# Where a graph kernel adds a node's own row: on GpSimd in SBUF, or through TensorE and VectorE

## The chip, the cores and the metric

The kernel runs on one core of one Trainium2 chip. The metric is the device time of one execution in microseconds (us).

## The reference, cut to what matters

Four graph layers follow one another on 100,000 node rows of 128 floats and 25,000 edges sorted by `dst`. The change touches the third, a graph convolution that is applied three times:

```python
def _propagate(h, src_a, dst_a, norm, n):
    return jax.ops.segment_sum(h[src_a] * norm[:, None], dst_a, num_segments=n)
...
src_a = jnp.concatenate([src, loop])      # loop: each node also receives its own row
dst_a = jnp.concatenate([dst, loop])
norm = dinv[src_a] * dinv[dst_a]
...
h = jax.nn.relu(gcn_layer(x, W1, b1))     # gcn_layer(h, W, b) = _propagate(h @ W, ...) + b
h = jax.nn.relu(gcn_layer(h, W2, b2))
h = gcn_layer(h, W3, b3)
```

A node's result is the sum over the edges that end in it, plus its own row ("own row" below), times a weight matrix, plus a bias.

## The kernel before

All edges are walked nine times, in rounds 0 to 8. A round takes them in 25 pairs; a pair is two groups, A (`b` = 0) and B (`b` = 1), of 500 edges each (4 columns `j` of 125 partitions). Because edges are sorted by `dst`, the edges of one node are a run, and a masked prefix scan along the edges sums each run. Each round writes one row per edge into a DRAM table (`table[r]`) and the next gathers from it. Rounds 4, 5 and 6 are the three convolutions. Most edges of a run carry only a part of the sum; only the edge that ends a run has all of it, and only such rows are gathered later.

For each group in rounds 4 to 6 the work is:

- GpSimd (POOL) issues four indirect DMAs that gather 500 source rows into `g_src[b]` (`gather`, L643). It waits until TensorE has read that buffer's last rows (`e_T`).
- SyncE (SP) loads the group's 500 own rows into `g_dst[b]` (`loads`, L303).
- TensorE (PE), in `edge_in`, transposes the gathered rows into PSUM bank `e` (L720, 4 transposes) and then the own rows into bank `r` (4 more, `e_self_T`). Before that it waits until ScalarE has read the last group's result from bank `e` (`e_rdy`).
- VectorE (DVE) scans bank `e` into `run[b]` (L1616), then adds bank `r` to it into `xdT[b]` (L1623, semaphore `self_add`).
- PE, in `edge_out`, multiplies `xdT[b]` by the weights and adds the bias, in bank `e` (L817, L819).
- ScalarE (ACT) scales bank `e` by the column `dv4` into `e_out[b]` (`edge_1`, L1183; every ACT row has the helper's line L1053), and SP stores it.

Beside the edges, in the same bodies, runs a dense chain over all node rows. It is most of the work: `x_to_cols`, `sage`, `x2_to_cols`, `gcn1`, `gcn2`, `gcn3` on PE, with ACT copying each result out of PSUM and DVE doing the statistics and additions. Every engine's order is written out by hand and is the same in each pair. PE in rounds 4 to 6:

```python
gcn3(A); x2_to_cols(A); x_to_cols(A); edge_in(A); gcn1(A); gcn3(B); x2_to_cols(B)
x_to_cols(B); edge_out(A); sage(A); gcn1(B); edge_in(B); gcn2(A); sage(B); gcn2(B); edge_out(B)
```

DVE: `scan(A)`, `u_rows(A)`, `u_rows(B)`, `u_scale(A)`, `z_stats(A)`, `scan(B)`, `x2_rows(A)`, `u_scale(B)`, `z_stats(B)`, `x2_rows(B)`. In it `u_rows` is a scalar_tensor_tensor (L1657), a tensor_tensor (L1660) and the statistics; `x2_rows` is a reciprocal (L1643) and a tensor_tensor (L1645). ACT at the pair's end: `z_rows(B)`, `edge_1(B)`, `relu(B, 2)` (writes `h2T`), `z_root(B)` (writes `z_sd`), and then, of the next pair, `h3_rows(A)`, `x2_cols(A)` (writes `x2T`).

Between two rounds PE does some small layers of the fourth layer's network (`radial`), while the last rows are stored and the first of the next round are gathered.

Of the kernel before, what the change touches and what calls it, by code (L numbers as in the profile page):

```python
# [83 lines left out]
def gnn_kernel(nc, a, out):  # L84
    with ExitStack() as ctx:
# [40 lines left out]
        names = ("srcp1 j1 tile1 cnt sq1 dv1 rcnt deg root dv2 dv4 cnt16 c3 c7 d7 e7 f7 dstf tmpa tmpb own").split()  # L126
# [111 lines left out]
        def flat(t):  # L238
# [163 lines left out]
        def _(sp):  # L402
# [93 lines left out]
            selfs = {3: (0, 1, 2), 4: (3,), 5: (4,), 6: (5,), 7: (6, 3)}  # L496

            def loads(r, k, part):
                for b in range(2):
                    g = 2 * k + b  # L500
                    if part.first:
# [212 lines left out]
        def _(pe):  # L714
# [67 lines left out]
            def body(r, k, part):  # L782
                K = r * PAIRS + k

                def edge_in(b):
# [1129 lines left out]
```

## Time and profile before

| | |
|---|---|
| median of 3 runs | 3982.08 us (3966.83 to 3989.8) |
| the profiled execution | 3975.5 us, span 3973.7 us |
| busy in the span | PE 2819.2 us (71%), DVE 3043.2 (77%), ACT 2079.5 (52%), POOL 2220.7 (56%) |
| instructions | PE 16452, DVE 10179, ACT 5343, POOL 2217 |
| TensorE clock, mean | 0.839 of full speed |

How the rows read. In a timeline a row is: start us, us busy, engine, line and operation, output<-inputs, partitions x elements, xcount (merged repeats); in brackets the idle time ahead of it on its engine and what ended it. A row of stretches is: the stretch, its length, then busy us with (xcount) for PE, PE's weight loads, DVE, ACT and POOL, then the granted TensorE clock, the DMA engines' busy share and GB/s. A row by tile gives the duration in ns as min/median/max and the first and last start. SPq is the SyncE queue, whose rows are DMA issues.

### The profile page before, as it was taken

How to read it: one execution, taken by the hardware profiler on the slowest of the kernel's cores; microseconds unless marked ns; L12 is line 12 of the kernel's file. 1: busy time of each engine (PE TensorE's matmuls, PEld its weight loads, DVE VectorE, ACT ScalarE, POOL GpSimd, SP SyncE). 2: the span in 40 equal slices, each digit the busy share in tenths (PEclk: the TensorE clock that was granted, in tenths of full speed). 3: DMA queues.
4: the chain of work that ended last, by engine and by line, in shares of the span. 5: the costliest groups of instructions: out<-in, count | busy, mean ns of one | idle time of the engine just before them, and what ended most of it. 6: DMA issues, size and time to landing. Idle time of an engine off the chain costs nothing.

```text
span 3973.7 us, 79465 instructions
## 1 busy us (share of the span) xinstructions
PE 2819.2 (71%) x16452; PEld 2195.4 (55%) x16452; DVE 3043.2 (77%) x10179; ACT 2079.5 (52%) x5343; POOL 2220.7 (56%) x2217
## 2 busy tenths in 40 slices
PE   3777768888888862327999899989999323366665
PEld 3666666666566642225677677667776222245454
DVE  6878785777689867875888688867888788676676
ACT  1111115777689951225777687777777555311111
POOL 4777764444356645652555355534554565477776
PEclk9877778999899975557999999999999655677777
DMA  3455447999787779995555455555555566433332
GB/s 98 139 144 139 135 120 156 238 244 238 191 168 157 153 144 175 186 175 139 169 164 163 137 162 166 165 150 149 163 162 154 141 157 155 120 100 97 99 97 79
DMA packets 708371, 604.85 MB, mean 152 GB/s; under 512 B 90945, under 2 KB 579161, under 8 KB 708206
## 3 DMA queue, kind: packets, MB, share of 16 engines
q1 hardware_dynamic: 637886, 461.46, 39.1%
q0 software_dynamic: 70400, 142.50, 21.2%
q14 instruction: 61, 0.50, 0.0%
q8 instruction: 24, 0.39, 0.0%
HBM read 348.97 MB, written 256.46 MB: 152 GB/s over the span
## 4 chain that ended last, share of the span: by engine, by line
DVE 33%; issue 18%; POOL 11%; PE 11%; ACT 10%; DMA 8%; SPq 6%; DVEq 2%; ACTq 1%; POOLq 0%
DVE run L1616 6%; SPq L303 5%; POOL g_src L643 5%; POOL out_dram L698 4%; DVE u_st L1517 4%; DVE v_sb L1660 4%; DMA loc<-table 3%; DVE v_sb L1657 3%; POOL g_dst L643 2%; DVE z_st L1517 2%; PE ps_e L817 2%; ACT e_out L1053 2%; DMA table<-loc 2%; ACT x_out L1053 2%; DVE u_mv L1520 2%
## 5 line engine op out<-in xcount | busy, mean ns | idle before, releaser
L643 POOL DMA_INDIRECT g_src<-table,index_slot_or_local x1000 | 992.3, 992 | 919.9 <-PE ps_e L720 530.8
L643 POOL DMA_INDIRECT g_src<-table,index_slot_or_zero x600 | 611.0, 1018 | 594.1 <-PE ps_e L720 220.0
L1616 DVE TENSOR_TENSOR_SCAN run<-mask,run,ps_e 128x500 f32<-128x500 f32 (+1 forms) x250 | 313.2, 1253 | 233.1 <-PE ps_e L720 205.1
L1053 ACT ACTIVATE x_out<-v_sb,u_nb,u_rs 125x128 f32<-125x128 f32 x1000 | 413.0, 502 | 0.0
L725 PE MATMUL ps_r<-ident,run 128*125 128x128 f32 x400 | 95.0, 376 | 345.5 <-DVE run L1616 343.6
L867 PE MATMUL ps_h<-x2T,w_gcn 128*128 128x500 f32 x500 | 262.7, 607 | 57.5 <-ACT x2T L1053 56.0
L731 PEld LDWEIGHTS ps_h<-w_gcn,h2T 128*125 128x125 f32 x2000 | 257.8, 190 | 68.3 <-issue 63.5
L725 PEld LDWEIGHTS ps_r<-ident,run 128*125 128x125 f32 x400 | 72.1, 254 | 401.2 <-DVE run L1616 399.2
L720 PE MATMUL ps_e<-ident,g_src 125*128 125x125 f32 x1200 | 217.2, 312 | 106.4 <-DMA g_src<-table,index_slot_or_local 78.1
L876 PE MATMUL ps_h<-h1T,w_gcn 128*128 128x500 f32 x500 | 258.4, 598 | 26.7 <-ACT h1T L1053 26.7
L731 PEld LDWEIGHTS ps_z<-w_sage_self,xT 128*125 128x125 f32 x2000 | 251.0, 188 | 37.2 <-issue 34.5
L731 PE MATMUL ps_h<-w_gcn,h2T 128*125 128x128 f32 x2000 | 266.2, 277 | 4.3 <-issue 3.6
L643 POOL DMA_INDIRECT g_src<-in_x_dram,index_src x200 | 209.6, 1048 | 103.4 <-issue 57.3
L720 PEld LDWEIGHTS ps_e<-ident,g_src 125*128 125x128 f32 x1200 | 160.9, 162 | 186.6 <-issue 82.5
L731 PE MATMUL ps_z<-w_sage_self,xT 128*125 128x128 f32 x2000 | 260.7, 273 | 0.0
L643 POOL DMA_INDIRECT g_dst<-in_x_dram,index_dst x200 | 205.8, 1029 | 60.9 <-issue 59.7
L698 POOL DMA_INDIRECT out_dram<-e_out,index_out_row x200 | 198.3, 991 | 68.8 <-issue 60.0
L1517 DVE BATCH_NORM_STATS2 z_st<-z_sb 125x6 f32<-125x128 f32 x1000 | 218.0, 280 | 22.3 <-ACT z_sb L1053 22.0
L1053 ACT ACTIVATE h2T<-ps_h,b_col 128x500 f32<-128x500 f32 x250 | 171.5, 686 | 119.8 <-PE ps_h L876 118.5
L1517 DVE BATCH_NORM_STATS2 u_st<-v_sb 125x6 f32<-125x128 f32 x1000 | 218.1, 281 | 8.5
L1053 ACT ACTIVATE e_out<-ps_e,col_dv 125x128 f32<-125x128 f32 x600 | 171.0, 368 | 60.3 <-PE ps_e L819 58.6
L817 PEld LDWEIGHTS ps_e<-w_gcn,xdT 128*125 128x125 f32 x1200 | 142.7, 187 | 93.2 <-DVE xdT L1623 92.4
(285 smaller groups left out, 7455.5 us busy)
## 6 DMA issues: line engine op xcount, KB each, us to landing
table<-e_out SPq DMA_DIRECT2D x400, 224.0 KB
g_dst<-table SPq DMA_DIRECT2D x300, 224.0 KB
x_in<-in_x_dram SPq DMA_DIRECT2D x200, 224.0 KB
out_dram<-x_out SPq DMA_DIRECT2D x200, 224.0 KB
table<-loc SPq DMA_DIRECT2D x150, 224.0 KB
loc<-table SPq DMA_DIRECT2D x150, 224.0 KB
g_src<-table,index_slot_or_local POOLq DMA_INDIRECT x1000
work<-in_dst_ext_dram SPq DMA_DIRECT2D x50, 250.5 KB
```

Source lines behind the costliest of these rows:

```text
L303: eng.dma_start(dst[lo:hi], src[lo:hi]).then_inc(sm, 16)
L643: pool.indirect_dma_start(out=dst[:, j, :], out_offset=None, in_=src, in_offset=bass.IndirectOffsetOnAxis(ap=index[:, j:j + 1], axis=0)).t ...
L698: pool.indirect_dma_start(out=out, out_offset=bass.IndirectOffsetOnAxis(ap=target[:, j:j + 1], axis=0), in_=e_out_all[b][:, j, :], in_offs ...
L720: i = nc.tensor.transpose(ps[bank][:, j * P:(j + 1) * P], src(j), ident[0:P, 0:P])
L725: i = nc.tensor.transpose(rows(bank)[:, j, :], src[:, j * P:(j + 1) * P], ident[:, :])
L731: i = mm(rows(bank)[:, j, :], lhs[:, j * P:(j + 1) * P], w, start=(j == 0 if bias is not None else True), stop=bias is None, skip_group_ch ...
L817: mm(rows(bank)[:, j, :], run_self[b][:, j * P:(j + 1) * P], w_gcn[r - 4][:, :], start=j == 0, stop=False, skip_group_check=True)
L867: mm(ps["h1"][:, 0:C], w_gcn[0][:, :], x2T[b][:, :], start=True, stop=True).then_inc(s["h1_ps"], 1)
L876: mm(ps["h2"][:, 0:C], w_gcn[1][:, :], h1T[b][:, :], start=True, stop=True).then_inc(s["h2_ps"], 1)
L1053: return nc.scalar.activation(out_, in_, func, bias=bias, scale=scale)
L1517: q.inc(v.bn_stats(sts[:, j, :], x[:, j, :]))
L1616: v.tensor_tensor_scan(run[b][:, :], mask[:, bass.ds(g * C, C)], ps[e_bank(r, b)][:, 0:C], run[1 - b][:, C - 1:C], ALU.mult, ALU.add).then ...
```

## The change

- For rounds 4 to 6, GpSimd adds the own rows to the gathered rows in SBUF (`add_own`, one tensor_tensor of 125x512 f32 a group), and PE transposes the sum. The 4 transposes of own rows and the DVE addition L1623 go; `edge_out` multiplies `run[b]` itself.
- An edge's own row is `table[r - 1]` at the edge's own place. It is now added to every row of a run ahead of the scan, so for the sum at the run's end to hold it once, the rows of edges that end no run are made zero when they are written: the ACT scale column is `dv4e` (`dv4` times `ends`) in rounds 4 and 5, and `c3` of round 3 is multiplied by `ends` too.
- Buffers alternate by pair: even pairs gather into `g_src` and load own rows into `g_dst`, odd pairs use `e1` and `e2`. The gather of pair k waits for the transposes of pair k - 2, before it was k - 1.
- On POOL the order becomes: gather (k, A), add (k - 1, B), gather (k, B), add (k, A).
- Group B gets PSUM bank `r` for itself, and group A keeps bank `e`.

```diff
         def e_bank(r, b):
-            if r in (1, 2):
+            if r in (1, 2, 4, 5, 6):
                 return "r" if b else "e"
...
+                    if r in (4, 5, 6):
+                        if not isinstance(k, int) or k >= 2:
+                            wait(sp, "own_sum", 2 * (r - 4) * PAIRS + g - 4, sep=True)
+                        transfer(sp, own_in[part.odd][b][:, :, :], edge_rows(table[r - 1], g), got_own[part.odd][b])
...
+            def add_own(r, k, b):
+                q = k % 2
+                nth = k // 2 + 1 + (r - 4) * ((PAIRS + 1) // 2, PAIRS // 2)[q]
+                pool.wait_ge(got_own[q][b], LOAD * nth)
+                pool.wait_ge(got_sum[q][b], 16 * J * nth)
+                pool.tensor_tensor(sum_in[q][b][:, :, :], sum_in[q][b][:, :, :], own_in[q][b][:, :, :], ALU.add
+                                   ).then_inc(s["own_sum"], 1)
...
+                    elif r in (4, 5, 6):
+                        if k >= 2:
+                            wait(pool, "e_T", G + b - 4)
+                        gather(sum_all[q][b], table[r - 1], column(index, g), got_sum[q][b])
+                        if b:
+                            add_own(r, k, 0)
+                        elif k:
+                            add_own(r, k - 1, 1)
...
-                    wait_dma(pe, got_src[b], K + 1, 16 * J)
-                    to_cols(e_bank(r, b), lambda j: g_src[b][:, j, :]).then_inc(s["e_T"], 1)
                     if r in (4, 5, 6):
-                        wait_dma(pe, got_self[b], 3 * PAIRS + (r - 4) * PAIRS + k + 1, LOAD)
-                        to_cols(r_bank(r, b), lambda j: self_in[0][b][:, j, :]).then_inc(s["e_self_T"], 1)
+                        buf = sum_in[part.odd]
+                        wait(pe, "own_sum", 2 * (K - 4 * PAIRS) + b)
...
-                        wait(pe, "self_add", 2 * (K - 4 * PAIRS) + b)
+                        wait(pe, "scan", G)
...
-                            mm(rows(bank)[:, j, :], run_self[b][:, j * P:(j + 1) * P], w_gcn[r - 4][:, :],
+                            mm(rows(bank)[:, j, :], run[b][:, j * P:(j + 1) * P], w_gcn[r - 4][:, :],
...
-                        by_col(e_out[b], rows(e_bank(r, b)), "dv4", g, ACT.Relu if r < 6 else ACT.Copy
+                        by_col(e_out[b], rows(e_bank(r, b)), "dv4e" if r < 6 else "dv4", g,
...
-                    if r in (4, 5, 6):
-                        q = 2 * (K - 4 * PAIRS) + b
-                        wait(dve, "scan", G)
-                        wait(dve, "e_self_T", q)
-                        v.tensor_tensor(run_self[b][:, :], ps[r_bank(r, b)][:, 0:C], run[b][:, :], ALU.add
-                                        ).then_inc(s["self_add"], 1)
```

PE's program inside round 4's loop, from `gcn1(B)` to `edge_out(B)`, before (a final _0 or _1 in a buffer's name is the group):

```order
L867 MATMUL ps_h1<-x2T_1,w_gcn0 128x500
L280 REGISTER_ALU
L720 MATMUL ps_e<-ident,g_src_1 128x125 x4
L720 MATMUL ps_r<-ident,g_dst_1 128x125 x4
L876 MATMUL ps_h2<-h1T_0,w_gcn1 128x500
L280 REGISTER_ALU
L731 MATMUL ps_z<-w_sage_self,xT_1 125x128 x4
L734 MATMUL ps_z<-b_wide0,pick3 125x512
L876 MATMUL ps_h2<-h1T_1,w_gcn1 128x500
L280 REGISTER_ALU
L817 MATMUL ps_e<-w_gcn0,xdT_1 125x128 x4
```

The same place in the changed kernel, in an odd pair:

```order
L896 MATMUL ps_h1<-x2T_1,w_gcn0 128x500
L285 REGISTER_ALU
L747 MATMUL ps_r<-ident,e1_1 128x125 x4
L905 MATMUL ps_h2<-h1T_0,w_gcn1 128x500
L285 REGISTER_ALU
L758 MATMUL ps_z<-w_sage_self,xT_1 125x128 x4
L761 MATMUL ps_z<-b_wide0,pick3 125x512
L905 MATMUL ps_h2<-h1T_1,w_gcn1 128x500
L285 REGISTER_ALU
L846 MATMUL ps_r<-w_gcn0,run_1 125x128 x4
```

Nothing else changed its place: the four transposes of `g_dst_1` are gone, and group B stands in bank `r` throughout.

POOL at the start of round 4, before (one row stands for the first of four gathers, with what it waits for):

```order
L643 DMA g_src_1<-table3,index_slot_or_local 128x128 [waits e_T]
L643 DMA g_src_1<-table3,index_slot_or_local 128x128 x3
L643 DMA g_src_0<-table3,index_slot_or_local 128x128 [waits e_T]
L643 DMA g_src_0<-table3,index_slot_or_local 128x128 x3
L643 DMA g_src_1<-table3,index_slot_or_local 128x128 [waits e_T]
```

And in the changed kernel, from the second group on:

```order
L651 DMA g_src_1<-table3,index_slot_or_local 128x128 x4
L665 TENSOR_TENSOR g_src_0<-g_src_0,g_dst_0 125x512 [waits got_sum0_0,got_own0_0]
L651 DMA e1_0<-table3,index_slot_or_local 128x128 x4
L665 TENSOR_TENSOR g_src_1<-g_src_1,g_dst_1 125x512 [waits got_sum0_1,got_own0_1]
L651 DMA e1_1<-table3,index_slot_or_local 128x128 x4
L665 TENSOR_TENSOR e1_0<-e1_0,e2_0 125x512 [waits got_sum1_0,got_own1_0]
L651 DMA g_src_0<-table3,index_slot_or_local 128x128 [waits e_T]
L651 DMA g_src_0<-table3,index_slot_or_local 128x128 x3
L665 TENSOR_TENSOR e1_1<-e1_1,e2_1 125x512 [waits got_sum1_1,got_own1_1]
L651 DMA g_src_1<-table3,index_slot_or_local 128x128 [waits e_T]
```

An addition now stands between every two groups of gathers, and it waits for two DMAs: the gather of the group before, and SP's load of its own rows.

## Rows read from the trace of the kernel before

**Rows 1.** The page's first line.

```profile
span 3973.7 us, 79465 instructions
```

**Rows 2.** Busy time in one pair of round 4.

```profile
1929.32:1944.96 15.64, 14.24 (x96) 10.99 (x94) 13.39 (x49) 12.35 (x33) 8.10 (x8) 1.00 0.58 164
```

**Rows 3.** Timeline of POOL, round 5: gather of A of pairs 1 and 24.

```profile
2272.15 0.94 POOL L643 DMA_INDIRECT g_src<-table,index_slot_or_local  x1 [15.68 <-PE ps_e L720]
...
2632.10 1.24 POOL L643 DMA_INDIRECT g_src<-table,index_slot_or_local  x1 [3.27 <-PE ps_e L720]
```

**Rows 4.** Timeline of PE, one pair of round 4.

```profile
1945.52 1.08 PE L867 MATMUL ps_h<-x2T,w_gcn 128*128 128x500 f32 x2 [0.35 <-ACT x2T L1053]
...
1951.66 0.65 PE L720 MATMUL ps_e<-ident,g_src 125*128 125x125 f32 x4
1952.14 0.59 PE L720 MATMUL ps_r<-ident,g_dst 125*128 125x125 f32 x4
1952.57 1.01 PE L876 MATMUL ps_h<-h1T,w_gcn 128*128 128x500 f32 x2
...
1955.00 1.08 PE L876 MATMUL ps_h<-h1T,w_gcn 128*128 128x500 f32 x2 [0.34 <-ACT h1T L1053]
1956.51 1.14 PE L817 MATMUL ps_e<-w_gcn,xdT 128*125 128x128 f32 x8 [0.44 <-DVE xdT L1623]
...
1961.02 1.08 PE L867 MATMUL ps_h<-x2T,w_gcn 128*128 128x500 f32 x2 [0.35 <-ACT x2T L1053]
```

**Rows 5.** Timeline of ACT, the same pair's end.

```profile
1958.02 1.14 ACT L1053 ACTIVATE e_out<-ps_e,col_dv 125x128 f32<-125x128 f32 x4 [0.79 <-PE ps_e L819]
...
1959.60 0.32 ACT L1053 ACTIVATE z_sd<-z_mv,eps_col 125x4 f32<-125x4 f32 x1
...
1960.26 0.61 ACT L1053 ACTIVATE x2T<-ps_x2T 128x500 f32<-128x500 f32 x1
```

**Rows 6.** Timeline of DVE, the same pair.

```profile
1945.36 1.25 DVE L1616 TENSOR_TENSOR_SCAN run<-mask,run,ps_e 128x500 f32<-128x500 f32 x1
1946.73 0.68 DVE L1623 TENSOR_TENSOR xdT<-ps_r,run 128x500 f32<-128x500 f32 x1
1947.33 0.68 DVE L1657 SCALAR_TENSOR_TENSOR v_sb<-h_sb 125x512 f32<-125x512 f32 x1
...
1950.05 0.67 DVE L1657 SCALAR_TENSOR_TENSOR v_sb<-h_sb 125x512 f32<-125x512 f32 x1
...
1954.40 1.25 DVE L1616 TENSOR_TENSOR_SCAN run<-mask,run,ps_e 128x500 f32<-128x500 f32 x1
...
1956.37 0.17 DVE L1643 RECIPROCAL z_rs<-z_sd 125x4 f32<-125x4 f32 x1
```

**Rows 7.** Timeline of DVE in round 2: a scan without the addition.

```profile
999.88 1.25 DVE L1616 TENSOR_TENSOR_SCAN run<-mask,run,ps_e 128x500 f32<-128x500 f32 x1 [1.21 <-PE ps_e L720]
1001.05 0.67 DVE L1657 SCALAR_TENSOR_TENSOR v_sb<-loc 125x512 f32<-125x512 f32 x1
```

**Rows 8.** Timeline of POOL, round 4: two gathers of group A.

```profile
1945.02 1.25 POOL L643 DMA_INDIRECT g_src<-table,index_slot_or_local  x1 [3.18 <-PE ps_e L720]
1946.57 0.94 POOL L643 DMA_INDIRECT g_src<-table,index_slot_or_local  x1 [0.30 <-issue]
```

**Rows 9.** Timeline of POOL at the start: computing instructions.

```profile
3.29 0.53 POOL L628 IOTA col_own<- 125x200 f32 x1
...
4.16 0.29 POOL L636 TENSOR_SCALAR_AFFINE_SELECT ident<-ident 128x128 f32<-128x128 f32 x1 [0.17 <-POOL lane_i L633]
```

**Rows 10.** By tile: DVE's two-input addition in `x2_rows`, round 4.

```profile
L1645 DVE TENSOR_TENSOR x<-z_sb,z_rs x45: 691/691/693, 1882.3 to 2225.5; 125x512 f32<-125x512 f32 x45
```

**Rows 11.** Timeline of SP's queue: own rows of A's next group.

```profile
1951.23 0.85 SPq L303 DMA_DIRECT2D g_dst<-table  x2
```

**Rows 12.** Timelines at the start of round 5: POOL's first gather, PE's first `edge_in`.

```profile
2246.79 0.94 POOL L643 DMA_INDIRECT g_src<-table,index_slot_or_local  x1 [24.23 <-issue]
...
2270.83 1.04 PE L720 MATMUL ps_e<-ident,g_src 125*128 125x125 f32 x4
```

More of the change, by code:

```diff
@@ L125, in gnn_kernel @@
         src_i, dst_i, slot_or_zero, slot_or_local, out_row = (t[0:P, :] for t in index_of.values())
-        names = ("srcp1 j1 tile1 cnt sq1 dv1 rcnt deg root dv2 dv4 cnt16 c3 c7 d7 e7 f7 dstf tmpa tmpb own").split()
+        names = ("srcp1 j1 tile1 cnt sq1 dv1 rcnt deg root dv2 dv4 cnt16 c3 c7 d7 e7 f7 dstf tmpa tmpb own ends dv4e").split()
         col = {n: sb(f"col_{n}", [P, T]) for n in names}
@@ L199, in gnn_kernel @@
         xdT = pair_of("xdT", [128, C])
-        run_self = xdT
         self_in = [g_dst, loc[1], loc[2]]
-        e1 = pair_of("e1", [P, J, D])
+        e1_all = pair_of("e1", [128, J, D])
+        e1 = [t[0:P] for t in e1_all]
         e2 = pair_of("e2", [P, J, D])
@@ L246, in gnn_kernel @@
             "u_step z_step z_step2 u_step2 u_var u_std u_scl x_out_rdy loc1_ps loc1_sb loc2_ps loc2_sb v_rdy "
-            "e_T e_self_T e_dT_sb scan self_add e_rows e_mean e_ps_free e_var e_std e_rdy e_shift e_w e_vv "
+            "e_T e_dT_sb scan own_sum e_rows e_mean e_ps_free e_var e_std e_rdy e_shift e_w e_vv "
             "step0 step3 step7 step8 root_T root_cut root_put root_in lane_set diag "
@@ L258, in gnn_kernel @@
         put_e = pair_sem("put_e")
+        got_own = [pair_sem(f"got_own{q}") for q in range(2)]
+        got_sum = [pair_sem(f"got_sum{q}") for q in range(2)]
+        sum_all = [g_src_all, e1_all]
+        sum_in = [g_src, e1]
+        own_in = [g_dst, e2]
         put_xs = pair_sem("put_xs")
@@ L512, in loads @@
                             wait(sp, "e_w", 2 * g - 3, sep=True)
-                        elif r != 4 or not isinstance(k, int) or k:
-                            wait(sp, "e_self_T", 2 * (r - 4) * PAIRS + g - 2, sep=True)
                         for i, t in enumerate(selfs[r]):
@@ L663, in body @@
                         gather(g_dst_all[b], a["x"], column("dst", g), got_dst[b])
+                    elif r in (4, 5, 6):
[6 more added lines that the diff above has]
+                            add_own(r, k - 1, 1)
+                        if k == PAIRS - 1 and b:
+                            add_own(r, k, 1)
                     else:
@@ L1356, in _ @@
             st.inc(v.tensor_tensor(col["tmpa"][:, :], dst_i[:, :], next_i[:, :], ALU.not_equal))
+            st.inc(v.tensor_tensor(col["ends"][:, :], dst_i[:, :], next_i[:, :], ALU.not_equal))
             st.inc(v.tensor_scalar(centre_i[:, :], centre_i[:, :], NB - 1, None, ALU.bitwise_and))
@@ L1507, in late_columns @@
                 st.wait()
-                st.inc(v.tensor_scalar(col["c3"][:, :], col["c3"][:, :], 0.25, None, ALU.mult))
+                st.inc(v.tensor_tensor(col["dv4e"][:, :], col["dv4"][:, :], col["ends"][:, :], ALU.mult))
+                st.inc(v.scalar_tensor_tensor(out=col["c3"][:, :], in0=col["c3"][:, :], scalar=0.25,
+                                              in1=col["ends"][:, :], op0=ALU.mult, op1=ALU.mult))
                 st.inc(v.tensor_scalar(col["e7"][:, :], col["e7"][:, :], (1 - ALPHA) ** 2, None, ALU.mult))
```

14 lines of the change are left out of this document (10 added, 4 removed).

## The prediction

> **What bounds the kernel now.** The page's first line gives the span, 3973.7 us [rows 1]. The change works in rounds 4 to 6 alone, so I looked at the stretches of the span first and then at one pair of round 4. There PE is busy 14.24 of 15.64 us at full clock (1.00, the 2.4 GHz level), DVE 13.39, ACT 12.35 and POOL 8.10 [rows 2]. No engine is full and none is far from it, so the chain of waits inside a pair must be read. The pair takes 15.65 us on average: from the gather of pair 1 to that of pair 24 of round 5 there are 23 pairs in 359.95 us [rows 3]. Rounds 4 to 6 have 75 pairs, some 1174 us.
>
> I lay the pair out from PE's `gcn1(A)`, at 1945.52, as zero; the next one starts at 15.50 [rows 4]. PE starts `edge_in(B)` at 6.14 and `gcn2(A)` at 7.05 [rows 4]. From there the order of the chain is PE, ACT, PE: `gcn2(B)` waits for `h1T`, which ACT writes behind `h2T(A)`, and comes 2.43 later, at 9.48. Then PE waits 0.44 for DVE's `xdT` and starts `edge_out(B)` at 10.99 [rows 4]. ACT starts `e_out(B)` 1.51 later, then `h2T`, `z_sd` 1.58 behind the start of `e_out` and `x2T` 2.24 behind it, and `gcn1(A)` of the next pair starts 3.00 behind it [rows 4, 5]. DVE runs beside this: scan A at -0.16, scan B at 8.88, and then z statistics until `z_sd(B)` lets it on [rows 6]. So three engines are tied in one loop, whose parts are 7.05 + 2.43 + 1.51 + 1.51 + 3.00 = 15.50.
>
> **What each part of the change does.**
>
> *PE's transposes of own rows* (600 in all). The four of group B take from 1952.14 to 1952.57, 0.43 us [rows 4]; group A's, just ahead of `gcn1(A)`, lie under the wait for ACT's `x2T` (0.35 idle is shown there [rows 4]) and shorten nothing. So 0.43 goes from the first part.
>
> *Bank `r` for group B.* `edge_in(B)` no longer waits for `e_out(A)`. In this pair no idle time is shown there, but the first transposes take 0.65 where group B's own rows take 0.59 [rows 4], so they came late; I take 0.15, an estimate. First part: 7.05 - 0.43 - 0.15 = 6.47.
>
> *DVE's addition.* With it, the next instruction starts 1.97 behind a scan, in both groups [rows 6]; without it, in round 2, 1.17 [rows 7]. So 0.80 a group, 1.60 a pair. Scan B now starts at -0.16 + 9.04 - 0.80 = 8.08 and ends at 9.33.
>
> *`edge_out(B)` on `run`.* `gcn2(B)` starts at 6.47 + 2.43 = 8.90; its record is 1.08 long and the next matmul may start in its last 0.15, at about 9.83. The scan has ended by 9.33, so PE doesn't wait, with 0.50 to spare. Third part: 0.93 in place of 1.51.
>
> Sum: 6.47 + 2.43 + 0.93 + 1.51 + 3.00 = 14.34 us against 15.50, a gain of 1.16 a pair. For 75 pairs: 87 us. A lower bound of the pair is PE's own work, 14.24 - 2 x 0.43 = 13.4 [rows 2, 4]; it isn't reached, since the waits for `h1T` and `x2T` stay.
>
> *GpSimd's additions* (150). The trace has none. From below: DVE's own two-input instruction on 512 elements, 0.69 [rows 10]. From the rows of computing instructions on POOL: 128 elements in 0.29 and 200 in 0.53, 2.3 to 2.7 ns an element, 1.2 to 1.4 for 512 [rows 9]; from above twice the first, 2.3, if two inputs cost twice. I take 1.2, by the row that also reads and writes SBUF, and 0.30 of issue as between gathers [rows 8]. The Trainium skill (GPSIMD Engine Reference, Performance versus the Vector engine) has 4497 ns for 2048 f32 elements, by which an estimate for 512 is 1.12 us. POOL's pair is then 8.10 + 8 x 0.30 [rows 2, 8] + 2 x 1.5 = 13.5 us, under 14.34. At 0.69 it is 12.5, at 2.3 it is 15.7. The cover is POOL's idle time, 7.5 of 15.64 now, of which 0.8 is left.
>
> *The waits ahead of an addition.* Behind the waiting addition all later gathers are queued on POOL. The gather it waits for was issued four gathers (5 us) earlier, so that wait is short. The own rows: SP issues those of A's next group at 5.71 [rows 11], and its place in SP's order isn't moved. So the addition can start at about 8 to 9, and PE wants its result in the next pair's `edge_in(A)`, which stands just ahead of the next zero, at about 13.4. The doubled buffers let the gather of pair k start a pair earlier, so a delay here is not handed to PE unless it exceeds 3 us. I cost it at nothing.
>
> *Start of a round.* PE now needs two gathers and an addition ahead of its first `edge_in`: 8 x 1.25 + 1.5 = 11.5 us behind 2246.79, 2258.3. PE comes there at 2270.83, because of `radial` [rows 12]. Hidden, with 12 us to spare; without `radial` it would cost 6.5 us a round.
>
> *New columns* `ends`, `dv4e`: two instructions on 125x200 in the preparation, under 1 us. ACT's and SP's counts don't change.
>
> *DVE against GpSimd.* POOL's gather takes 0.94, but the one that starts at 1945.02, while DVE is in a two-input addition on SBUF, takes 1.25 [rows 8]. DVE's 45 such additions take 691 to 693 ns, never longer [rows 10]. So the two engines do meet, and there POOL gives way and DVE doesn't; but a gather reads only a column of indices, and an addition reads two whole tiles. From below DVE loses nothing, a gain of 1.16. From above each addition holds DVE off while it lasts. DVE has six two-input instructions a pair (L1657, L1660 and L1645, twice each), 6 x 0.69 = 4.1 of 14.3 us, in four clusters. If an addition of 1.2 us falls anywhere, each cluster's start lies in it with a chance of 1.2/14.3 and waits 0.6 on average: 0.2 an addition, 0.4 a pair, some of it covered by the 0.50 to spare ahead of `edge_out(B)`. I take 0.16 off, a gain of 1.0. The Trainium skill (SBUF — State Buffer, Who interferes with whom) says that a DVE instruction with two SBUF inputs contends with a GpSimd instruction that reads SBUF, and that whichever starts first holds the other off for its whole length. The trace agrees for one side and can't show the other. By that rule the end from above holds, and rival 3 is its worst case.
>
> 75 x 1.0 = 75 us less than the profiled execution's 3975.5 gives 3900.5. That execution lies 0.17% under the median, 3982.08, so it needs no correction. **Forecast: 3900 us.**
>
> **Rivals.**
>
> 1. *POOL becomes the bound, or DVE is held off half the time.* If an addition with its issue costs 2.1 instead of 1.5, POOL's pair is 10.5 + 4.2 = 14.7, and each two-input DVE instruction makes POOL wait up to 1.4 more (L1657 and L1660 stand together). For it: POOL would have 0.8 to spare only, and the gather that took 1.25 in place of 0.94 shows that it does yield. Against it: 2.1 is far above both rows. A pair of 14.9 to 15.4: a gain of 0.25 to 0.75, 19 to 56 us, 3920 to 3957. Chance 0.20.
> 2. *No gain.* POOL's additions cost 2.3 and its pair is 15.7, as now; or the loop closes by another wait. Within 20 us of 3975. Chance 0.08.
> 3. *Slower: additions lock DVE out for their whole length.* POOL's phase is fixed by the gathers and own rows, so it isn't random: an addition may meet the same cluster in every pair. If both do, just behind the start, DVE loses 2 x 1.2 = 2.4 a pair, less 0.50 to spare: 1.9 against the gain of 1.16, 0.75 x 75 = 56 us slower, 4031. It decides from 1.66 us lost on DVE a pair. For it: scan A ends at about 1.1 and `u_rows(A)` follows at once, and group B's addition, four gathers (5.2) and its own length behind A's at 8 to 9, comes at 14.7 to 15.7, which is that moment. Against it: DVE's records were never stretched, and A's addition at 8 to 9 lies under scan B, which has one SBUF input. Chance 0.10.
> 4. *More than computed.* The loop loosens further, towards PE's 13.4: a pair of 14.1 or less, 116 us or more, 3859 or less. Chance 0.05.
>
> The likeliest, a gain of 0.75 to 1.5 a pair (3863 to 3919), has 0.57.
>
> **How the numbers follow.** The range 3860 to 3950 takes the likeliest and most of rival 1 (to a gain of 0.35 a pair), and leaves out 0.05 + 0.08 + 0.10 less a little; it holds 0.8. A change of 0.5% (20 us) is about what a measurement can tell from none. Faster by more: 0.57 + 0.05 + 0.19 = 0.81; within: 0.09; slower: 0.10.
>
> **What would show it in the profile after.** No rows of L1623, and 600 fewer transposes into bank `r` from `g_dst`. 150 POOL tensor_tensors, 1.1 to 1.4 us each. The pair at 14.3 to 14.6; PE's `edge_out(B)` without a wait for DVE; PE idle ahead of `gcn1(A)` longer, about 0.8 to 0.9, and DVE idle ahead of `z_rs` about 1.4. POOL idle 0.5 to 1 us a pair; if that is gone, rival 1 holds. L1657, L1660 or L1645 longer than 0.69 would show that GpSimd holds DVE off; each 0.1 us a pair beyond the 0.50 costs 7.5 us. Rounds 0 to 3, 7 and 8 as before, to 2 us each. The forecast is wrong if the additions take over 2 us, if one meets the same DVE cluster in every pair, or if PE waits for `own_sum`.

## The result, and the profile after

The changed kernel takes 3935.93 us (median of 4, 3928.6 to 3941.16) against 3979.06 us for the kernel before on the same chip: a ratio of 0.9909, 95% interval 0.9888 to 0.993. It is 43 us faster where 75 to 79 were forecast; the time lies in the range of 3860 to 3950, but the gain is little more than half of the forecast.

The page's first line after the change, which answers to [rows 1]:

```profile
span 3930.4 us, 78142 instructions
```

The profiled execution took 3932.16 us, 43.3 less than the 3975.5 of the one before. The row of `edge_out`'s bias matmul (L819 before, L848 after) stands once in every group of rounds 4 to 6, so it cuts the span into parts. By engine, line and tile (count; shortest, median, longest in ns; first and last start), before:

```profile
L819 PE MATMUL ps_e<-length,early x150: 381/381/382, 1856.3 to 3081.4; 76*125 76x512 bf16 x150
```

and after, where each group has its own bank:

```profile
L848 PE MATMUL ps_e<-length,early x75: 381/382/383, 1844.5 to 3023.4; 76*125 76x512 bf16 x75
L848 PE MATMUL ps_r<-length,early x75: 381/381/382, 1852.2 to 3030.2; 76*125 76x512 bf16 x75
```

From the first to the last it takes 1225.1 us before and 1185.7 after, 39.4 less. Ahead of it 11.8 are gone, behind it 7.9 have come; the first of these rows lies between 1844 and 1891 us in the kernels below, whose code ahead of round 4 differs by the new columns at most, so I give the parts outside no cause. In what follows the pair is the measure: the time from the fourth to the fiftieth such row of a round, by 23, as a mean over three rounds. In round 4 after the change those two rows, from the timeline of PE (start, length), are:

```profile
1866.47 0.38 PE L848 MATMUL ps_r<-length,early 76*125 76x512 bf16 x1
...
2211.57 0.38 PE L848 MATMUL ps_r<-length,early 76*125 76x512 bf16 x1
```

345.10 / 23 = 15.00 us. Over the three rounds it is 15.09 after and 15.66 before: 0.58 less, where 1.0 was forecast. (Pairs are printed to two decimals and their differences taken from three, so a difference may be 0.01 off the printed ones.)

The groups of costliest instructions in rounds 4 to 6 (1840 to 3060 us; busy time, mean ns, idle time ahead and what ended it) show where it went:

```profile
L1684 DVE SCALAR_TENSOR_TENSOR v_sb<-h_sb 125x512 f32<-125x512 f32 x154 | 166.1, 1079 | 2.8 <-ACT h_sb L1082 2.8
L1672 DVE TENSOR_TENSOR x<-z_sb,z_rs 125x512 f32<-125x512 f32 x150 | 130.0, 867 | 5.2
L1687 DVE TENSOR_TENSOR v_sb<-v_sb,x 125x512 f32<-125x512 f32 x154 | 118.1, 767 | 5.3
L665 POOL TENSOR_TENSOR g_src<-g_src,g_dst 125x512 f32<-125x512 f32 x76 | 96.9, 1275 | 88.0 <-DMA g_dst<-table 84.6 <-DMA g_src<-table,index_slot_or_local 2.9
L665 POOL TENSOR_TENSOR e<-e 125x512 f32<-125x512 f32 x72 | 93.3, 1296 | 97.2 <-DMA e<-table 96.6
L846 PE MATMUL ps_r<-w_gcn,run 128*125 128x128 f32 x600 | 84.0, 283 | 49.6 <-DVE run L1649 49.6
```

Undisturbed the three DVE rows take 668, 692 and 692 ns (the first experiment below; [rows 10] has `x2_rows` before). They are now 1079, 867 and 767: 0.411 x 154 + 0.175 x 150 + 0.075 x 154 = 101 us of stretching, 1.35 a pair. POOL isn't the bound: ahead of its additions it idles 185 us, 2.5 a pair, nearly all of it until own rows have landed (`g_dst<-table`, `e<-table`). And PE still waits for DVE ahead of `edge_out(B)`, 49.6 us, now for scan B.

One pair, which answers to [rows 4], [rows 6] and [rows 8]. PE's timeline:

```profile
1945.77 1.08 PE L896 MATMUL ps_h<-x2T,w_gcn 128*128 128x500 f32 x2 [0.78 <-ACT x2T L1082]
...
1951.66 0.59 PE L747 MATMUL ps_r<-ident,e 125*128 125x125 f32 x4
1952.09 1.01 PE L905 MATMUL ps_h<-h1T,w_gcn 128*128 128x500 f32 x2
...
1954.52 1.08 PE L905 MATMUL ps_h<-h1T,w_gcn 128*128 128x500 f32 x2 [0.34 <-ACT h1T L1082]
1956.19 1.14 PE L846 MATMUL ps_r<-w_gcn,run 128*125 128x128 f32 x8 [0.59 <-DVE run L1649]
...
1960.70 1.08 PE L896 MATMUL ps_h<-x2T,w_gcn 128*128 128x500 f32 x2 [0.78 <-ACT x2T L1082]
```

DVE's:

```profile
1945.80 1.25 DVE L1649 TENSOR_TENSOR_SCAN run<-mask,run,ps_e 128x500 f32<-128x500 f32 x1
1946.97 1.51 DVE L1684 SCALAR_TENSOR_TENSOR v_sb<-h_sb 125x512 f32<-125x512 f32 x1
...
1954.88 1.25 DVE L1649 TENSOR_TENSOR_SCAN run<-mask,run,ps_r 128x500 f32<-128x500 f32 x1
...
1956.24 1.38 DVE L1672 TENSOR_TENSOR x<-z_sb,z_rs 125x512 f32<-125x512 f32 x1
```

POOL's:

```profile
1946.63 1.28 POOL L665 TENSOR_TENSOR e<-e 125x512 f32<-125x512 f32 x1
...
1955.80 1.27 POOL L665 TENSOR_TENSOR g_src<-g_src,g_dst 125x512 f32<-125x512 f32 x1 [2.56 <-DMA g_dst<-table]
```

Group B's addition runs from 1946.63 to 1947.91. DVE's `u_rows(A)`, released by the scan in the middle of it, ends at 1948.48, 0.57 behind the addition's end: it did nearly all its work afterwards. Group A's addition runs from 1955.80 to 1957.07, and `x2_rows`, which starts in it, ends at 1957.62, 0.55 behind it. SP issues A's own rows at 1951.71 (0.48 later than in [rows 11]), they land some four microseconds later, and that landing starts A's addition; four gathers on comes B's. So the meeting isn't chance: in 76 passes `u_rows(A)` is stretched in 60 (the mean of those at L1684 is 1.84 us), and `x2_rows` in 54, always the one that A's addition meets (mean 1.17).

### The profile page after: what moved, and what is told of

It is laid out like the page before. It is cut to its first block, busy times and chain, and to the rows that moved or that the text cites. A ratio compares the mean times of both kernels' runs of the same rounds, so it can differ in the third digit from the quotient of the medians.

```text
span 3930.4 us, 78142 instructions
## 1 busy us (share of the span) xinstructions
PE 2753.6 (70%) x15852; PEld 2140.7 (54%) x15852; DVE 3046.3 (78%) x10031; ACT 2089.7 (53%) x5343; POOL 2444.1 (62%) x2367
## 3 DMA queue, kind: packets, MB, share of 16 engines
q1 hardware_dynamic: 637886, 461.46, 40.7%
## 4 chain that ended last, share of the span: by engine, by line
DVE 32%; issue 19%; PE 12%; POOL 12%; ACT 10%; DMA 7%; SPq 5%; DVEq 2%; ACTq 1%; POOLq 0%
POOL g_src L651 6%; DVE v_sb L1684 5%; SPq L308 4%; DVE v_sb L1687 4%; DVE u_st L1550 4%; POOL g_dst L651 3%; DVE run L1649 3%; DMA loc<-table 3%; POOL out_dram L725 3%; DVE z_st L1550 2%; ACT e_out L1082 2%; PE ps_h L758 2%; ACT x_out L1082 2%; DVE u_mv L1553 2%; DMA table<-loc 2%
## 5 line engine op out<-in xcount | busy, mean ns | idle before, releaser
L651 POOL DMA_INDIRECT g_src<-table,index_slot_or_local x712 | 717.7, 1008 | 397.7 <-issue 212.8
L1649 DVE TENSOR_TENSOR_SCAN run<-mask,run,ps_e 128x500 f32<-128x500 f32 (+1 forms) x175 | 219.2, 1252 | 237.3 <-PE ps_e L747 210.4
L651 POOL DMA_INDIRECT e<-table,index_slot_or_local x288 | 302.3, 1050 | 76.9 <-issue 72.8
L747 PE MATMUL ps_e<-ident,g_src 125*128 125x125 f32 x756 | 144.5, 326 | 93.2 <-DMA g_src<-table,index_slot_or_local 82.6
L1672 DVE TENSOR_TENSOR x<-z_sb,z_rs 125x512 f32<-125x512 f32 x250 | 199.4, 798 | 8.6
L1684 DVE SCALAR_TENSOR_TENSOR v_sb<-h_sb 125x512 f32<-125x512 f32 x200 | 196.8, 984 | 2.8 <-ACT h_sb L1082 2.8
L1082 ACT ACTIVATE h2T<-ps_h,b_col 128x500 f32<-128x500 f32 x250 | 171.5, 686 | 42.2 <-PE ps_h L905 39.4
```

Of the source, the lines that this page charges most:

```text
L651: pool.indirect_dma_start(out=dst[:, j, :], out_offset=None, in_=src, in_offset=bass.IndirectOffsetOnAxis(ap=index[:, j:j + 1], axis=0)).t ...
L1082: return nc.scalar.activation(out_, in_, func, bias=bias, scale=scale)
L1649: v.tensor_tensor_scan(run[b][:, :], mask[:, bass.ds(g * C, C)], ps[e_bank(r, b)][:, 0:C], run[1 - b][:, C - 1:C], ALU.mult, ALU.add).then ...
L1672: v.tensor_tensor(x2[part.parity][b][:, :, :], z_sb[b][:, :, :], bc(z_rs[b][:, :]), ALU.mult).then_inc(s["x2_rdy"], 1)
L1684: v.scalar_tensor_tensor(out=flat(v_sb[b]), in0=h3, scalar=SLOPE, in1=h3, op0=ALU.mult, op1=ALU.max).then_inc(s["h3_used"], 1)
```

## Experiments

All run with the kernel before on the same chip. "Pair" is the mean defined above, "DVE" the means in ns of the scalar_tensor_tensor of u (L1684), the addition of u (L1687) and `x2_rows` (L1672) between 20 us after the first and 10 us before the last of those rows of rounds 4 to 6 (so for the change they differ a little from the groups above).

| kernel | median us | ratio to before [95%] | pair us | DVE ns |
|---|---|---|---|---|
| before | | 1 | 15.66 | 676 / 692 / 692 |
| the change | 3935.93 | 0.9909 [0.9888, 0.993] | 15.09 | 1100 / 772 / 865 |
| tiny addition | 3886.17 | 0.9773 [0.9742, 0.9804] | 14.12 | 668 / 692 / 692 |
| write only | 3877.88 | 0.9757 [0.9719, 0.9794] | 14.12 | 669 / 692 / 692 |
| one more wait | 3867.28 | 0.9748 [0.969, 0.9806] | 14.23 | 676 / 699 / 708 |
| before, no own rows | 3878.72 | 0.9728 [0.9678, 0.9778] | 14.11 | 667 / 692 / 692 |
| own rows early | 3995.02 | 0.9974 [0.9956, 0.9993] | 15.52 | 1155 / 718 / 743 |
| own rows early, wait | 3893.0 | 0.9743 [0.9697, 0.9789] | 14.15 | 682 / 691 / 704 |
| half addition | 3920.66 | 0.9826 [0.978, 0.9872] | 14.52 | 732 / 861 / 771 |
| wait, one bank | 3907.63 | 0.9765 [0.9718, 0.9812] | 14.21 | 674 / 692 / 715 |
| before, transposes only | 3903.09 | 0.9819 [0.9783, 0.9856] | 14.53 | 667 / 692 / 692 |
| before, addition only | 3958.7 | 0.9958 [0.9941, 0.9975] | 15.45 | 675 / 692 / 692 |
| copy for addition | 3905.77 | 0.9804 [0.9786, 0.9822] | 14.38 | 695 / 826 / 725 |

They ran on several chips, on which the kernel before took 3975.11 to 4005.59 us (the last for own rows early, with and without the wait, half addition, and wait with one bank). So kernels are compared by ratio and pair, not by median.

### Does the addition itself hold DVE off?

Tiny addition, with the same waits and gathers:

```diff
-pool.tensor_tensor(sum_in[q][b][:, :, :], sum_in[q][b][:, :, :], own_in[q][b][:, :, :], ALU.add
+pool.tensor_tensor(sum_in[q][b][:, 0, 0:8], sum_in[q][b][:, 0, 0:8], own_in[q][b][:, 0, 0:8], ALU.add
```

> The changed kernel, but each GpSimd addition takes 8 elements a partition instead of 512; the rest of the own rows is left out of the sums. Everything else (loads, waits, order, banks) stands. In the changed kernel L1684, L1687 and L1672 take 1079, 767 and 867 ns on average in rounds 4 to 6 instead of 670 to 692, about 100 us in 75 pairs, and the pair is about 15.1 us. Theory A (the additions hold DVE off while they last): those three go back to 0.67 to 0.69 us, the pair comes to 14.3 to 14.5 us, and the kernel is 40 to 60 us faster than the changed one, 3875 to 3900. Theory B (the loop closes by another wait than I laid out, and DVE's longer records only fill idle time): DVE's records shrink but the pair stays at 15.0 or more, under 10 us of gain.

Measured: the stretching is gone and the pair is 14.12. The additions cost 0.96 us a pair (15.09 against 14.12), 72 us, where the prediction took 0.16. It also shows what the rest of the change gives: 15.66 - 14.12 = 1.54, more than the 1.16 of the sum, and more than the expectation had, whose pair was 14.3 to 14.5. PE's pair, in the timeline of this kernel:

```profile
1946.66 1.08 PE L896 MATMUL ps_h<-x2T,w_gcn 128*128 128x500 f32 x2 [0.92 <-ACT x2T L1082]
...
1952.98 1.01 PE L905 MATMUL ps_h<-h1T,w_gcn 128*128 128x500 f32 x2
...
1955.41 1.08 PE L905 MATMUL ps_h<-h1T,w_gcn 128*128 128x500 f32 x2 [0.34 <-ACT h1T L1082]
1956.33 1.04 PE L846 MATMUL ps_r<-w_gcn,run 128*125 128x128 f32 x8
...
1960.74 1.08 PE L896 MATMUL ps_h<-x2T,w_gcn 128*128 128x500 f32 x2 [0.78 <-ACT x2T L1082]
```

`edge_out(B)` comes 0.92 behind `gcn2(B)`, without a wait.

Write only: three memsets of the same tile size in place of the addition, together at least as long.

```diff
...
+for i in range(2):
+    pool.memset(loc[i][b][:, :, :], 0.0).then_inc(s["filled"], 1)
+pool.memset(loc[2][b][:, :, :], 0.0).then_inc(s["own_sum"], 1)
```

> The changed kernel, but in place of each addition GpSimd writes zeros into three tiles of 512 elements a partition (about 0.49 us each by the memsets at the program's start, 1.3 to 1.5 in all, so at least the addition's length); it reads nothing from SBUF, and the own rows are left out of the sums. It keeps the time that the addition takes on GpSimd and drops its two reads. Theory A1 (it is the reads that hold DVE off): DVE's two-input records stay at 0.67 to 0.69 us, the pair is 14.3 to 14.6 us, the time that of the tiny addition to 10 us. Theory A2 (any GpSimd instruction on SBUF holds it off): DVE's records are as long as in the changed kernel or longer, the time 3930 or more. Theory C (GpSimd's own time paces the loop): about 3930 although DVE's records are short.

Measured, in the groups from 1900 to 2200 us: the memsets last 0.54 each, 1.6 a group, longer than an addition, and DVE doesn't notice.

```profile
L670 POOL MEMSET loc<- 125x512 f32 x86 | 43.0, 535 | 23.7 <-DMA g_dst<-table 12.1 <-DMA e<-table 11.6
L1689 DVE SCALAR_TENSOR_TENSOR v_sb<-h_sb 125x512 f32<-125x512 f32 x42 | 28.1, 669 | 0.0
```

Its pair is 14.12, as with the tiny addition. So it isn't POOL's occupied time, nor its writes, but its reads.

Copy: one input in place of two, and written to a tile that nobody reads.

```diff
-pool.tensor_tensor(sum_in[q][b][:, :, :], sum_in[q][b][:, :, :], own_in[q][b][:, :, :], ALU.add
...
+pool.tensor_copy(loc[0][b][:, :, :], sum_in[q][b][:, :, :]
```

> The changed kernel, with GpSimd's addition left out and in its place, behind the same waits, a copy of the gathered rows (one SBUF input, 125x512) to a tile that nobody reads. It asks whether it takes GpSimd two inputs to hold VectorE off, or one. Theory R (any reading of SBUF by a computing instruction does it, for as long as it lasts): VectorE's two-input instructions are stretched again, in proportion to the copy's length; with a copy of about 0.9 us a pair takes 14.5 to 14.9 us, 3895 to 3925 us. Rival (only two-input instructions meet): 667, 692 and 692 ns as with the tiny addition, 14.1 us a pair, 3875 to 3890 us.

Measured: the copies last 0.61 us where nothing holds them, and up to 1.17. From 1900 to 2200 us:

```profile
L1689 DVE TENSOR_TENSOR v_sb<-v_sb,x 125x512 f32<-125x512 f32 x42 | 35.1, 836 | 1.4
L668 POOL COPY loc<-e 125x512 f32<-125x512 f32 x22 | 16.7, 761 | 28.0 <-DMA e<-table 23.4 <-DMA e<-table,index_slot_or_local 4.6
```

One read is enough: the pair is 14.38, 0.26 over the tiny addition. The expectation, which guessed a copy of 0.9 us, had 14.5 to 14.9; at 0.61 the effect is there and smaller.

Half addition: two of four chunks, the other half left out.

```diff
-pool.tensor_tensor(sum_in[q][b][:, :, :], sum_in[q][b][:, :, :], own_in[q][b][:, :, :], ALU.add
+pool.tensor_tensor(sum_in[q][b][:, 0:2, :], sum_in[q][b][:, 0:2, :], own_in[q][b][:, 0:2, :], ALU.add
```

> The changed kernel, with GpSimd adding own rows in two of the four chunks of each group only (the other half of the addition is left out), so that one addition takes about 0.7 us instead of 1.27. Theory (VectorE is held off for as long as an addition lasts): the cost falls in proportion, from 0.96 us a pair (15.08 against 14.12) to some 0.5; a pair of 14.6 us, 3895 to 3915 us. Rival (each meeting costs a fixed amount, whatever the addition's length): 15.0 us a pair, 3925 to 3940 us. Second rival (a shorter addition misses the moment): 14.2 us, 3870 to 3885.

Measured: 14.52, 0.40 over the tiny addition where the whole one costs 0.96; 14.6 was expected. Neither rival, a fixed cost of each meeting (15.0) or a miss (14.2), holds: the cost falls with the length, and the stretched row is now another (L1687 861 ns): a shorter addition meets another instruction, but meets one.

### What sets the moment?

Own rows early: SP asks for each group's own rows one pair sooner.

```diff
-wait(sp, "own_sum", 2 * (r - 4) * PAIRS + g - 4, sep=True)
-transfer(sp, own_in[part.odd][b][:, :, :], edge_rows(table[r - 1], g), got_own[part.odd][b])
...
+wait(sp, "own_sum", 2 * (r - 4) * PAIRS + g - 2, sep=True)
+transfer(sp, own_in[1 - part.odd][b][:, :, :], edge_rows(table[r - 1], g + 2), got_own[1 - part.odd][b])
```

> The changed kernel, with each group's own rows asked for one pair earlier. Theory (the additions meet the rows of u because group A's addition waits for its own rows, which holds POOL in step with VectorE): that wait, 84.6 us in 36 places after the change, goes; POOL runs ahead, and group B's addition, four gathers behind A's, starts at another moment of VectorE's pair. The mean of the scalar_tensor_tensor of u falls from 1079 ns towards 668 if that moment is free (then 3870 to 3890 us), or another two-input instruction takes the stretch (then 3900 to 3940). Rival (the moment has nothing to do with the own rows): the stretches stay on the same two instructions with the same means, and the time stays at 3936 within 0.5%.

Measured: the wait for own rows went, as expected, and the kernel came to within 0.3% of before, a pair of 15.52. Neither forecast had that: I had looked at the three large instructions only. POOL's timeline:

```profile
1941.07 0.94 POOL L655 DMA_INDIRECT g_src<-table,index_slot_or_local  x1 [0.30 <-issue]
1942.04 1.28 POOL L669 TENSOR_TENSOR e<-e 125x512 f32<-125x512 f32 x1
1945.03 0.96 POOL L655 DMA_INDIRECT g_src<-table,index_slot_or_local  x1 [1.72 <-PE ps_r L751]
...
1949.74 1.29 POOL L669 TENSOR_TENSOR g_src<-g_src,g_dst 125x512 f32<-125x512 f32 x1
1952.90 0.96 POOL L655 DMA_INDIRECT e<-table,index_slot_or_local  x1 [1.87 <-PE ps_e L751]
```

and DVE's:

```profile
1941.98 1.89 DVE L1688 SCALAR_TENSOR_TENSOR v_sb<-h_sb 125x512 f32<-125x512 f32 x1
...
1948.93 0.69 DVE L1676 TENSOR_TENSOR x<-z_sb,z_rs 125x512 f32<-125x512 f32 x1
...
1949.75 1.31 DVE L1704 SCALAR_TENSOR_TENSOR u_nb<-u_mv,u_rs 125x4 f32<-125x4 f32 x1
```

POOL now waits for PE's transposes, which free the gather's buffer, and holds step with the pair through them. Its two additions meet two other instructions: the second scalar_tensor_tensor of u, and the one on 125x4 that ACT's output needs, 1.31 us in place of 0.16. Behind the latter stand the statistics of z, `z_sd` and ACT's `x2T`, and PE's wait for that grows from 0.78 to 1.53:

```profile
1954.16 1.08 PE L900 MATMUL ps_h<-x2T,w_gcn 128*128 128x500 f32 x2 [1.53 <-ACT x2T L1086]
```

From 1900 to 3000 us the small instruction has a mean of 620 ns where it had 161, 0.92 us a pair; with the three large ones, 1.13, DVE loses some 2.05 a pair, and the loop 15.52 - 14.12, some 1.39.

One more wait: the change, with group B's addition held until DVE is through the rows of u of group A.

```diff
                         elif k:
+                            if k >= 2:
+                                wait(pool, "v_rdy", 2 * (CHAIN[r] * PAIRS + k - 1 - 2))
                             add_own(r, k - 1, 1)
```

> The changed kernel, complete, with one wait more: group B's addition on GpSimd waits until DVE has finished u_rows(A)'s two-input instructions of the same pair (v_rdy). In the changed kernel that addition starts at 0.8 to 1.3 us behind the start of scan A and so meets L1684 of group A (records of 1.5 and 2.0 us); here it starts at about 2.7 us, in DVE's statistics, which last 1.3 us, as long as the addition. GpSimd waits 1.9 to 2.6 us a pair for own rows, so it has the time. Theory A: L1684's mean falls from 1.08 to at most 0.8 us, the pair to 14.5 to 14.8, the kernel to 3890 to 3915. If the phase isn't what decides (theory B or C): no change, 3925 to 3945.

Measured: in the groups from 1840 to 3060 us,

```profile
L1674 DVE TENSOR_TENSOR x<-z_sb,z_rs 125x512 f32<-125x512 f32 x150 | 106.1, 707 | 5.2
L1686 DVE SCALAR_TENSOR_TENSOR v_sb<-h_sb 125x512 f32<-125x512 f32 x154 | 104.8, 680 | 2.8 <-ACT h_sb L1084 2.8
L665 POOL TENSOR_TENSOR e<-e 125x512 f32<-125x512 f32 x72 | 95.6, 1328 | 94.0 <-DMA e<-table 53.3 <-DVE v_sb L1689 40.7
L848 PE MATMUL ps_r<-w_gcn,run 128*125 128x128 f32 x600 | 78.0, 273 | 0.8 <-DVE run L1651 0.8
```

The additions are as many and no shorter (of the 76 instructions at each place three at most are stretched still); only their moment differs. POOL waits 40.7 us in all for DVE (only in odd pairs, whose tile is `e`; in even ones its gathers end just late enough by themselves), the pair is 14.23, shorter than the 14.5 to 14.8 expected, and the wait of PE's matmuls ahead of `edge_out(B)` falls from 49.6 us to 0.8. The 125x4 instruction is still met, in 61 passes (mean 1.08 us); here DVE idles a little later anyway (0.49 for `z_sd`), and the pair is 0.11 over the tiny addition's. This complete kernel beats both others: 2.5% faster than before where the change is 0.9% faster.

Own rows early together with such a wait (on v of the other pair's group B):

```diff
+if k >= 2:
+    wait(pool, "v_rdy", 2 * (CHAIN[r] * PAIRS + k - 2 - 2) + 1)
```

> Own rows one pair earlier, and group B's addition waits for v of the other pair's group B, so that it starts just behind the rows of u. Theory: both additions then lie where VectorE works on statistics and on the scan; its three two-input instructions stay within 2% of 668, 692 and 692 ns, a pair takes 14.1 to 14.3 us, and the time is 3860 to 3880 us, as with the one wait alone (3867). Rival (POOL is nearly full and any wait on it costs): a pair of 14.6 us or more, 3900 us or more.

Measured: pair 14.15, ratio 0.9743, the same as with the one wait within the intervals. Against the early rows alone, 15.52, the wait takes 1.37 us off every pair. The time, 3893.0, lies over the 3860 to 3880 expected because the kernel before, too, took 4005.59 on that chip. From 1900 to 2200 us POOL is busy 222.75 us in 205 instructions, and beside the issue ahead of its gathers it still waits some 18 us for PE's transposes and 7 for DVE: it is near to full, not full.

### What do the parts of the change give without contention?

The kernel before without own rows (neither transposed nor added, one bank), and then each half alone: the transposes kept and DVE's addition left out, and the addition kept (of whatever bank r holds) with the transposes left out.

> The kernel before, with the own rows' transposes and the DVE addition dropped in rounds 4 to 6 (the own rows are still loaded and waited for, but left out of the sums); one PSUM bank for both groups, gathers as before. It measures what those two parts are worth with no GpSimd work at all. By my layout of the pair: 0.43 from the transposes and 0.58 from the addition ahead of edge_out(B), so 1.0 us a pair, 75 us, 3900 to 3910. If the layout was too generous (another chain takes over at once), a gain of 20 to 40 us: then the gain that was missing in the changed kernel was never there.

```diff
-wait(pe, "self_add", 2 * (K - 4 * PAIRS) + b)
+wait(pe, "scan", G)
...
-v.tensor_tensor(run_self[b][:, :], ps[r_bank(r, b)][:, 0:C], run[b][:, :], ALU.add
```

> The kernel before, with VectorE's addition of own rows in rounds 4 to 6 left out; TensorE still transposes them into bank r, and nobody reads them. It splits the 1.54 us a pair that go when own rows go altogether (15.66 to 14.12). Theory S (the prediction's sum): without the addition the last part shrinks by 0.58 and the transposes keep their 0.43, so a pair takes 15.1 us and the kernel some 42 us less than before. Theory V (VectorE's two additions of 0.80 were what held the loop, and the transposes lay beside it): 14.1 to 14.2 us a pair, some 115 us less than before.

```diff
-to_cols(r_bank(r, b), lambda j: self_in[0][b][:, j, :]).then_inc(s["e_self_T"], 1)
...
-wait(dve, "e_self_T", q)
```

> The kernel before, with the transposes of own rows in rounds 4 to 6 left out; VectorE still adds bank r, as it stands, to its scan. Theory S: 0.43 of TensorE's time goes, of which the wait for VectorE's addition gives back most: 15.2 to 15.5 us a pair, 10 to 35 us less than before. Theory V: the transposes lay beside the loop: 15.6 us a pair, within 0.3% of before.

Measured pairs: 15.66 with both, 14.53 without the addition, 15.45 without the transposes, 14.11 without either. Taken away first, DVE's additions are worth 1.13, where the sum had 0.58, and the transposes then 0.42, which is the 0.43 of the sum; in the other order the transposes are worth 0.22 and the additions 1.34. So the two terms have no price each apart from the other; only their sum, 1.56, has one (the first of these expectations had 1.0). For the additions both theories were wrong (a pair of 15.1, or of 14.1 to 14.2); for the transposes theory S holds (15.2 to 15.5). The trace of before shows the loop that I had not counted. DVE, at the same pair's start and end:

```profile
1944.54 0.18 DVE L1643 RECIPROCAL z_rs<-z_sd 125x4 f32<-125x4 f32 x1 [1.20 <-ACT z_sd L1053]
...
1960.04 0.18 DVE L1643 RECIPROCAL z_rs<-z_sd 125x4 f32<-125x4 f32 x1 [1.20 <-ACT z_sd L1053]
```

Between the two it has no idle time worth showing until the statistics that end at 1958.84, and from 1944.54 over both scans and both additions to `edge_out(B)`, `e_out(B)` and `z_sd(B)` the chain comes back to the next `z_rs`. Both additions, 1.60, stand on this loop, not only the wait at its end. That 1.13 of them come back, and then 0.42 from the transposes, fits PE's chain taking over at 14.53; this last step is argued, not shown. A second part is in the view of waits; PE before, from 1880 to 2960 us (total, times, longest):

```profile
PE ps_e L817 <- DVE xdT L1623: 29.4, 63, 0.8
...
PE ps_e L720 <- ACT e_out L1053: 10.8, 32, 0.4
```

The second row is `edge_in(B)` waiting for `e_out(A)` to leave bank `e`. With the transposes kept and one bank, and DVE's addition gone, it is:

```profile
PE ps_e L720 <- ACT e_out L1053: 0.8, 2, 0.4
```

So `e_out(A)` was late because DVE was.

One bank for both groups, in the kernel with one more wait:

```diff
-            if r in (1, 2, 4, 5, 6):
+            if r in (1, 2):
                 return "r" if b else "e"
```

> The kernel with group B's addition behind the rows of u of group A, but with both groups' edge rows in one PSUM bank again. The prediction gave the bank of its own 0.15 us a pair: then a pair takes 14.38 us instead of 14.23, and the time is 3878 us against 3867. Rival (the bank is worth nothing once the own transposes are gone, as the kernel before without own rows suggests, whose pair takes 14.11 us with one bank): 14.2 us a pair, 3867 us within 0.3%. Third (the transposes of group B wait for VectorE's scan of A to have read the bank, 1.2 us): 14.8 us a pair or more, 3910.

Measured: 14.21 against 14.23. The bank of its own gives nothing here, as the rival had it.

## Why the prediction was wrong

**The step that failed** is the price of DVE against GpSimd: 0.16 us a pair was taken, 0.96 measured (the change against the tiny addition). The prediction had the mechanism, its upper bound ("each addition holds DVE off while it lasts") and even the moment (rival 3 has group B's addition "comes at 14.7 to 15.7, which is that moment"), and then averaged over all phases (the moments within a pair at which an addition can start), though it had itself worked out the one that holds. In the layout the sentence that fails by it is "The scan has ended by 9.33": scan B runs from 9.11 to 10.36, since `u_rows(A)` took 0.84 longer and scan A started at 0.03 instead of -0.16. So `edge_out(B)` comes 1.67 behind `gcn2(B)` instead of 0.93, 0.74 more, while the first part is 0.15 shorter than computed. That is the whole difference in this pair:

6.32 + 2.43 + 1.67 + 1.51 + 3.00 = 14.93, against 6.47 + 2.43 + 0.93 + 1.51 + 3.00 = 14.34.

In the runs the DVE instruction does nearly all its work behind the addition (0.55 to 0.57 us of it), one input read by GpSimd is enough, and memsets are harmless. That fits what the Trainium skill states (SBUF — State Buffer, Who interferes with whom): a DVE instruction with two SBUF inputs contends with a GpSimd instruction that reads SBUF, for the other's whole length, and a write-only one doesn't. The prediction gave that rule the end of a range, since the trace of before couldn't show it.

**The sum of the rest was too small**, 1.16 against 1.54, and hid a part of the error: 0.80 too little was taken off and 0.38 too little put in. With its own 1.16 and the measured 0.96 the prediction would have had a gain of 0.20 a pair, 15 us, and a time outside its range; that the time lies inside is luck to that extent. The 0.38, by the tiny addition's kernel: 0.16 because the pair laid out was 15.50 and the average 15.66; 0.15 in the first part (6.32, not 6.47), 0.10 between `edge_out(B)` and `e_out(B)` (1.41, not 1.51) and 0.01 ahead of it, less 0.04 because the pair read there, 14.08, is under its average. Term by term:

- *Transposes 0.43*: 0.42 once DVE's addition is gone, as in the change; 0.22 while it stands.
- *Bank `r`, 0.15*: wrong cause. It gives nothing (14.21 with one bank, 14.23 with two); the wait that it was to remove came from DVE's addition.
- *DVE's addition*: 0.80 a group was right, but its worth in the loop is 1.13 or more, not 0.58: before the change DVE is busy nearly without a gap from `x2_rows` over both scans to `edge_out(B)`, so two additions lengthened that stretch. The prediction counted only the part of the chain at its end.
- *0.50 to spare ahead of `edge_out(B)`*: near. DVE lost 1.35 a pair and the loop 0.96, so 0.39 was covered.
- *Six two-input instructions a pair*: the one on 125x4, twice a pair, has two SBUF inputs as well and was left out. In the change its mean is 0.20 in place of 0.16, with own rows early 0.62.
- *GpSimd's addition 1.2*: 1.27. *POOL's pair 13.5*: it is not the bound, with 2.5 us idle a pair; that part of rival 1 didn't come.
- *The wait for own rows, at nothing*: it costs POOL 181 us, PE nothing directly. But it sets the phase (without it, in the kernel with own rows early, the additions meet other instructions), and so it does cost.
- *Start of a round hidden*: no run separates it. The gaps between rounds are 37.8 and 36.3 before, 38.1 and 42.4 after, 37.3 and 31.6 with one more wait.

**The rivals.** Rival 3 (slower, locked out for whole lengths) is the true mechanism at part of its strength: 1.35 us of DVE time a pair, not 2.4, and below the 1.66 from which it decides. B's addition meets the rows of u at their start, in 60 of 76 passes; A's meets `x2_rows` in 54, but late, for 0.48 us. Rival 1's pair of 14.9 to 15.4 and gain of 19 to 56 us hold the result. Its title has "DVE is held off half the time", and 1.35 of 2.4 us is about that; but it priced POOL's side, and POOL isn't the bound. Rival 2 is out; rival 4 is close to what the change gives without contention, 14.12 a pair and 3878 to 3886 us.

Expected signs: `edge_out(B)` without a wait for DVE was wrong (0.59 here); PE idle ahead of `gcn1(A)` was 0.78, forecast 0.8 to 0.9; DVE rows over 0.69 were the sign against it, and came. The pair was to be 14.3 to 14.6 and POOL's idle time 0.5 to 1 us of it; they are 15.09 and, ahead of the additions alone, 2.5. Of the three things that would make the forecast wrong, "if one meets the same DVE cluster in every pair" came nearly so, in 60 and 54 of 76 passes.

## What to carry to other kernels

When work moves to GpSimd, ask not only whether GpSimd has time but which DVE instructions with two SBUF inputs run at the moment when it starts, and work out that moment: here it was much the same in most passes (60 of 76), so the cost was no average over all moments: 0.96 us a pair at one moment, 0.11 at another, 1.39 at a third. If the engine has slack, one wait that places its instruction behind DVE's two-input cluster can be worth more than an earlier start; here it gave 0.85 us a pair, while making the input ready sooner lost 0.43. And read the worth of removed work on an engine over its whole stretch without a gap, not from the wait at its end: here the end showed 0.58 and the runs gave 1.13.

## What the runs showed of the hardware

- Where nothing holds it, a GpSimd tensor_tensor on 125x512 f32 takes 1.26 us, one on 125x256 0.72, a copy of 125x512 0.61, a memset 0.54.
- A DVE instruction with two SBUF inputs that meets it takes up to 2.25 us in place of 0.67 in the change, and up to 2.48 in place of 0.69 with own rows early. A small one doesn't escape: the one on 125x4 takes up to 1.27 in place of 0.16 in the kernel with one more wait, so that it, too, belongs in the list of instructions to keep clear of.
- It is not one-sided: additions last up to 1.74 and copies up to 1.17 us, and gathers 1.25 in place of 0.94 ([rows 8]), where DVE was first.
- DVE's scan, with one input in PSUM, and its statistics, with one input, show no stretching: the scan's mean is 1.25 us in every kernel and its longest 1.26, and the longest statistics instruction over 128 elements is 0.30 us before and after.
